# Moving the loads of the sorted rows of the expert blocks from SyncE's queue to ScalarE's

## The chip, the cores and the metric

The kernel runs on one core of a Trainium2 chip. A core has five engines that run their own instruction streams and meet at semaphores: TensorE (PE; PEld is its weight load), VectorE (DVE), ScalarE (ACT), GpSimd (POOL) and SyncE (SP). Transfers between HBM and on-chip memory are issued by an engine's sequencer into a queue of that engine and carried by 16 DMA engines. The metric is the device time in microseconds.

## The reference, cut to what matters

The model is one layer with three parts: cross attention from 4 x 128 latent rows to 4 x 2048 context rows, a linear attention, and a mixture of experts. The change is in the last part:

```python
shared = jax.nn.silu(flat @ sg) * (flat @ su) @ sd
probs = jax.nn.softmax(flat @ router_w, axis=-1)
topk_p, topk_i = jax.lax.top_k(probs, K_TOP)          # 2 of 8 experts
h = jax.nn.silu(jnp.einsum('nd,edf->nef', flat, wg)) * jnp.einsum('nd,edf->nef', flat, wu)
eo = jnp.einsum('nef,efd->ned', h, wd)
routed = jnp.einsum('ned,ne->nd', eo, cw)
```

There are 512 tokens of 512 numbers, 8 experts and two chosen experts a token, all in float32. Each expert has three matrices of 512 x 512: gate, up and down.

## The kernel before, in words

**Sorting.** After the router has chosen, every token is written twice into `row_scratch` in HBM by indirect DMAs of GpSimd (line 1560), at the place of its expert. The rows then lie in 15 blocks of 128 (`BLOCKS`): one for each expert, and seven more for experts with over 128 tokens. An expert of these seven is read from `owner` at run time (`find_expert`).

**One block.** Block j loads its 128 rows (`load_rows(j)`, 256 KB, three buffers `rows[:, j % 3]`, which the profile calls row_room), turns them on TensorE (line 1787), splits them on ScalarE and VectorE into a rounded high part (`rows_high`, line 1588) and a low part (`rows_low`, line 1651), and multiplies them with gate and up in three products each (lines 1782 to 1784) and with down in one (line 1894). The result goes to ScalarE (line 1628, y_out) and by a store on ScalarE's queue (line 1631, 256 KB) to `y_scratch`. Each weight matrix is a load of 1 MB on SyncE's queue (`load_unit`, line 1514, for gate and up; `load_down`, line 1519). Gate and up are split by `split_high` on ScalarE (line 1582) and `split_low` on VectorE (line 1647) before TensorE may use them.

**Loop of TensorE.** Pass j of its loop does gate(j), with the turns of hidden(j-1) between; then up(j), with the turns of rows(j+1) between; then down(j-1). At the head of up(j) it waits for the landing of rows(j+1):

```python
pe.wait_ge(split_lo, v + 1)
if j + 1 < BLOCKS:
    pe.wait_ge(rows_landed[(j + 1) % 3], 16 * ((j + 1) // 3 + 1))
```

**Order on SyncE.** The loop of SyncE goes gate(j), up(j), rows(j), down(j). The load of down(j) waits until the down product of block j-3 is done (`e_down_done`), so that what follows it in the order is issued when a pass of TensorE ends. From that moment on SyncE issues down(i+1), gate(i+2), up(i+2) and rows(i+2) in one group, where i is the pass that begins.

**Order on ScalarE.** In pass j: `split_high` of gate(j+1), the copy ht (line 1611), silu (line 1616), `rows_high(j+1)`, `split_high` of up(j+1), y_out (line 1628), the store (line 1631).

Of the kernel before, what the change touches and what calls it, by code (L numbers as in the profile page):

```python
# [13 lines left out]
P = 128  # L14
BATCH = 4
# [32 lines left out]
BLOCKS = EXPERTS + EXTRAS  # L48
# [1358 lines left out]
def experts(nc, d, keep):  # L1407
    with ExitStack() as ctx:
# [3 lines left out]
        def sem(name):  # L1412
            return ctx.enter_context(nc.semaphore(name))
# [12 lines left out]
        rows = keep["attn_early"].rearrange("p a (t n) -> p (a t) n", n=DIM)  # L1426
# [52 lines left out]
        scattered = sem("scattered")  # L1479
        rows_landed = [sem(f"rows_landed{i}") for i in range(3)]  # L1480
        rows_turned = sem("rows_turned")
# [23 lines left out]
        def unit_of(j, w):  # L1505
            return 3 + 2 * j + w
# [3 lines left out]
        @block.sync  # L1510
        def _(sp):
            def load_unit(v, expert):
                sp.wait_ge(split_lo, v - 3)
                sp.dma_start(raw[v % 4], d[WEIGHTS[(v - 3) % 2]][expert]).then_inc(raw_landed[v % 4], 16)

            def load_down(j, expert):
                if j >= 3:
                    sp.wait_ge(e_down_done, j - 2)
                sp.dma_start(down[j % 3], d["down"][expert]).then_inc(down_landed[j % 3], 16)

            def load_rows(j):
                if j >= 3:
                    sp.wait_ge(rows_turned, j - 2)
                sp.dma_start(rows[:, j % 3, :], d["row_scratch"][j * P:(j + 1) * P, :]).then_inc(rows_landed[j % 3], 16)

            expert_of = {j: j + 1 for j in range(EXPERTS)}

            def find_expert(j):
                if j >= EXPERTS:
                    s = j - EXPERTS  # L1530
                    expert_of[j] = sp.value_load(owner[0:1, s:s + 1], min_val=1, max_val=EXPERTS)

            load_unit(unit_of(0, UP), 1)
            load_unit(unit_of(1, GATE), 2)
            load_down(1, 2)
            load_unit(unit_of(1, UP), 2)
            load_unit(unit_of(2, GATE), 3)
            sp.wait_ge(scattered, 16 * 2 * BATCH)
            load_rows(0)
            load_rows(1)  # L1540
            sp.wait_ge(owner_ready, 1)
            for j in range(2, BLOCKS):
                if j > 2:
                    find_expert(j)
                    load_unit(unit_of(j, GATE), expert_of[j])
                load_unit(unit_of(j, UP), expert_of[j])
                load_rows(j)
                load_down(j, expert_of[j])
            for b in range(BATCH):
                sp.wait_ge(out_ready, b + 1)  # L1550
                sp.dma_start(d["out"][b], y[:, b, :]).then_inc(y_stored, 16)
            sp.wait_ge(y_stored, 16 * BATCH)
# [16 lines left out]
        @block.scalar  # L1569
        def _(act):  # L1570
            def split_high(v):
                act.wait_ge(raw_landed[v % 4], 16 * (v // 4 + 1))
                if v == 4:
                    act.wait_ge(gate_up_done, KT)
                elif v == 5:
                    act.wait_ge(gate_up_done, KT)
                elif v == 6:
                    act.wait_ge(shared_done, BATCH)
                elif v >= 7:

                    act.wait_ge(up_done if (v - 7) % 2 else gate_done, (v - 7) // 2 + 1)
                nc.scalar.activation(w_hi[v % 4], raw[v % 4], ACT.Copy).then_inc(split_hi, 1)

            def rows_high(j):
                act.wait_ge(rows_turned, j + 1)
                if j >= 2:
                    act.wait_ge(up_done, j - 1)
                nc.scalar.activation(rt_hi[:, j % 2], ps_rows, ACT.Copy).then_inc(rt_hi_ready, 1)

            nc.scalar.activation(routed[:], routed[:], ACT.Exp).then_inc(exp_ready, 1)  # L1590
            split_high(1)
            split_high(2)
            split_high(3)
            for f in range(KT):
                act.wait_ge(gate_up_done, f + 1)
                if f >= 2:
                    act.wait_ge(hidden_ready, f - 1)
                nc.scalar.activation(silu[:, f % 2, :], ps_gate[:, f % 2, :], ACT.Silu).then_inc(silu_ready, 1)
                act.wait_ge(hidden_ready, f + 1)
                nc.scalar.activation(h_hi[:, f, :], hidden[:, f % 2, :], ACT.Copy).then_inc(h_hi_ready, 1)  # L1600
            split_high(4)
            rows_high(0)

            for j in range(BLOCKS + 1):
                if j + 1 < BLOCKS:
                    split_high(unit_of(j + 1, GATE))
                if j >= 1:
                    act.wait_ge(h_turned, j)
                    if j >= 3:
                        act.wait_ge(e_down_done, j - 2)  # L1610
                    nc.scalar.activation(ht[:, (j - 1) % 2], ps_turn, ACT.Copy).then_inc(ht_ready, 1)
                if j < BLOCKS:
                    act.wait_ge(gate_done, j + 1)
                    if j >= 2:
                        act.wait_ge(e_hidden_ready, j - 1)
                    nc.scalar.activation(silu[:, j % 2, :], ps_gate[:, 0, :], ACT.Silu).then_inc(e_silu_ready, 1)
                if j + 1 < BLOCKS:
                    rows_high(j + 1)
                    split_high(unit_of(j + 1, UP))
                if j == 5:  # L1620
                    act.wait_ge(shares_turned, 1)
                    for i in range(LATE):
                        nc.scalar.activation(by_row[:, i], ps_shares[:, i], ACT.Copy).then_inc(by_row_ready, 1)
                if j >= 1:
                    act.wait_ge(e_down_done, j)
                    if j >= 3:
                        act.wait_ge(e_stored[(j - 1) % 2], 16 * ((j - 1) // 2))
                    nc.scalar.activation(y_out[:, (j - 1) % 2, :], ps_y[:, (j - 1) % 2, :], ACT.Copy).then_inc(y_copied, 1)
                if 1 <= j <= BLOCKS - LATE:
                    act.wait_ge(y_copied, j)  # L1630
                    nc.scalar.dma_start(d["y_scratch"][(j - 1) * P:j * P, :], y_out[:, (j - 1) % 2, :]).then_inc(e_stored[(j - 1) % 2], 16)
# [410 lines left out]
```

## Time and profile before

| what | value |
|---|---|
| median of 3 runs | 1424.73 us |
| the runs | 1422.96, 1424.73, 1426.99 us |
| span of the profiled execution | 1426.5 us |
| run nearest to that span | 1426.99 us, 0.5 us over it |
| TensorE busy | 1379.3 us, 97% of the span |
| mean granted TensorE clock | 0.993 |

The expert part is the last 208 us of the span: its first matmul starts at 1218 us. Its 15 blocks lie between 1254 and 1411 us. A pass of TensorE can be told in the profile by its y_out on ScalarE (line 1628), which starts when the down product at the end of a pass is done. The three buffers that take gate and up in turn go by the names up_raw, down_raw, late_room and gate_raw, and down goes to wo_room and late_room: the names are those of their earlier use.

### The profile page before, as it was taken

The page shows a single profiled execution, that of the slowest core. Times are in us where ns is not written, and L with a number is a line of the kernel's source. Part 1 is how long each engine was busy: PE and PEld are TensorE (multiplying, and loading weights), DVE is VectorE, ACT ScalarE, POOL GpSimd, SP SyncE. Part 2 cuts the span into 40 slices and gives each one's busy share as a digit, 9 for nine tenths or more (in the row PEclk, how much of TensorE's full clock was granted, in tenths as well). Part 3 has the DMA queues.
Part 4 walks back from the last instruction along what each step waited for, and adds up shares of the span by engine and source line. Part 5 has one row for each costly group of instructions (what it writes and reads, how often), then busy time and mean ns, then how long its engine had stood idle before and what let it go on. Part 6 is the DMA issues. An engine that isn't in the chain of part 4 may idle for free. (4 is left out here: it accounts for less than half of the span.)

```text
span 1426.5 us, 23291 instructions
## 1 busy us (share of the span) xinstructions
PE 1379.3 (97%) x8758; PEld 1128.3 (79%) x8758; DVE 852.6 (60%) x1422; ACT 795.9 (56%) x1237; POOL 832.1 (58%) x721
## 2 busy tenths in 40 slices
PE   5899999999999999999999999999999998999998
PEld 3578888888888888888888888888888576866654
DVE  6355656566665556666556566556555666657554
ACT  3356656666656666566666566666556413346552
POOL 3267767777767777767777677777666443200002
PEclk9999999999999999999999999999999999899999
DMA  6567776666676676666676756667688435569984
GB/s 239 188 112 132 115 138 104 126 117 134 117 137 119 111 130 115 131 129 119 111 131 114 138 111 130 126 118 122 118 179 125 148 126 184 205 242 347 369 312 146
DMA packets 115230, 218.08 MB, mean 153 GB/s; under 512 B 13360, under 2 KB 49200, under 8 KB 108976
## 3 DMA queue, kind: packets, MB, share of 16 engines
q1 hardware_dynamic: 111968, 209.00, 65.6%
q0 software_dynamic: 1280, 4.20, 0.9%
q10 hardware_dynamic: 1872, 3.41, 0.6%
q8 instruction: 70, 1.15, 0.4%
q14 instruction: 40, 0.33, 0.1%
HBM read 132.67 MB, written 16.78 MB: 105 GB/s over the span
## 5 line engine op out<-in xcount | busy, mean ns | idle before, releaser
L608 POOL TENSOR_TENSOR p_parts<-probs,p_parts 128x512 fp32r<-128x512 f32 x256 | 340.6, 1349 | 248.3 <-ACT p_parts L666 248.3
L666 ACT ACTIVATE p_parts<-probs 128x512 fp32r<-128x512 f32 x256 | 147.7, 625 | 237.7 <-PE banks L976 237.6
L792 DVE TENSOR_TENSOR probs<-banks,probs 128x1024 f32<-128x1024 f32 x128 | 156.7, 1224 | 146.1 <-ACT probs L672 146.1
L696 ACT ACTIVATE probs<-probs 128x1024 f32<-128x1024 f32 x128 | 135.9, 1061 | 140.3 <-POOL probs L615 140.3
L928 PE MATMUL banks<-wv_hi,x_hi 128*128 128x512 f32 x512 | 207.3, 405 | 4.6 <-PEq L170 4.6
L929 PE MATMUL banks<-wv_lo,x_hi 128*128 128x512 f32 x512 | 201.9, 394 | 0.0
L943 PE MATMUL banks<-x_hi,wk_hi 128*128 128x512 f32 x512 | 201.8, 394 | 0.0
L930 PE MATMUL banks<-wv_hi,x_lo 128*128 128x512 f32 x512 | 200.7, 392 | 0.0
L945 PE MATMUL banks<-x_hi,wk_lo 128*128 128x512 f32 x512 | 199.7, 390 | 0.0
L944 PE MATMUL banks<-x_lo,wk_hi 128*128 128x512 f32 x512 | 199.4, 389 | 0.0
L972 PE MATMUL banks<-p_parts,v_hi 128*65 128x128 f32 x1024 | 191.8, 224 | 0.0
L976 PE MATMUL banks<-p_parts,v_hi 128*65 128x128 f32 x1024 | 191.1, 223 | 0.0
L974 PE MATMUL banks<-p_parts,v_lo 128*64 128x128 f32 x1024 | 191.0, 223 | 0.0
L615 POOL TENSOR_SCALAR probs<-probs 128x1024 f32<-128x1024 f32 x128 | 156.8, 1225 | 15.9 <-DVE probs L792 11.5
L912 PE MATMUL banks<-queries,keys 128*128 128x256 f32 x1024 | 149.2, 288 | 0.8 <-DMA keys<-wo_room 0.8
L974 PEld LDWEIGHTS banks<-p_parts,v_lo 128*64 128x64 f32 x1024 | 138.9, 136 | 11.8 <-issue 0.6
L972 PEld LDWEIGHTS banks<-p_parts,v_hi 128*65 128x65 f32 x1024 | 139.6, 136 | 5.3 <-issue 0.5
L976 PEld LDWEIGHTS banks<-p_parts,v_hi 128*65 128x65 f32 x1024 | 139.2, 136 | 0.0
L672 ACT ACTIVATE probs<-banks 128x1024 f32<-128x1024 f32 x128 | 128.8, 1006 | 4.6 <-PE banks L912 4.6
L912 PEld LDWEIGHTS banks<-queries,keys 128*128 128x128 f32 x1024 | 129.6, 189 | 1.6 <-DMA keys<-wo_room 1.5
L930 PEld LDWEIGHTS banks<-wv_hi,x_lo 128*128 128x128 f32 x512 | 96.6, 189 | 21.7
L928 PEld LDWEIGHTS banks<-wv_hi,x_hi 128*128 128x128 f32 x512 | 97.0, 189 | 19.8 <-issue 5.4
(296 smaller groups left out, 2683.6 us busy)
## 6 DMA issues: line engine op xcount, KB each, us to landing
queries<-q_scratch SPq DMA_DIRECT2D x256, 128.0 KB, 6.5
keys<-wo_room SPq DMA_DIRECT2D x128, 256.0 KB, 5.6
keys<-turned_odd SPq DMA_DIRECT2D x128, 256.0 KB, 5.6
row_room<-in_ctx SPq DMA_DIRECT2D x64, 256.0 KB, 6.4
wo_room<-in_down SPq DMA_DIRECT2D x10, 1024.0 KB, 7.9
late_room<-in_gate SPq DMA_DIRECT2D x8, 1024.0 KB, 8.7
gate_raw<-in_up SPq DMA_DIRECT2D x8, 1024.0 KB, 10.2
up_raw<-in_gate SPq DMA_DIRECT2D x7, 1024.0 KB, 7.9
```

What stands on the lines that cost most here:

```text
L608: nc.gpsimd.tensor_tensor(p_parts[:, 1, j, :], probs[:, pair % 2, j, :], p_parts[:, 0, j, :].bitcast(F32), ALU.subtract).then_inc(p_lo_rea ...
L615: nc.gpsimd.tensor_scalar(mine, mine, CLIP / SCALE, -CLIP / SCALE, ALU.min, ALU.max).then_inc(clipped, 1)
L912: mm = nc.tensor.matmul(ps_s[:, j, i], keys[:, slot, 2 * (pair % 2) + j, i * P:(i + 1) * P], queries[:, pair % QUERY_SLOTS, j], start=True ...
L928: nc.tensor.matmul(out, x_hi[:, buf, k, cols], wv_hi[:, k, heads], start=(k == 0), stop=False)
L929: nc.tensor.matmul(out, x_hi[:, buf, k, cols], wv_lo[:, k, heads], start=False, stop=False)
L930: mm = nc.tensor.matmul(out, x_lo[:, buf, k, cols], wv_hi[:, k, heads], start=False, stop=(k == KT - 1))
L943: nc.tensor.matmul(ps_k, wk_hi[:, k, cols], x_hi[:, buf, k, :], start=(k == 0), stop=False)
L944: nc.tensor.matmul(ps_k, wk_hi[:, k, cols], x_lo[:, buf, k, :], start=False, stop=False)
L945: mm = nc.tensor.matmul(ps_k, wk_lo[:, k, cols], x_hi[:, buf, k, :], start=False, stop=(k == KT - 1))
L972: nc.tensor.matmul(sums[:, j, :], v_hi[:, i, 2 * m + j, :], p_parts[:, 0, j, cols], start=(i == 0), stop=False)
L974: nc.tensor.matmul(sums[0:DHEAD, j, :], v_lo[:, i, 2 * m + j, :], p_parts[:, 0, j, cols], start=False, stop=False)
L976: mm = nc.tensor.matmul(sums[:, j, :], v_hi[:, i, 2 * m + j, :], p_parts[:, 1, j, cols], start=False, stop=(i == ROW_TILES - 1))
```

## The change

The 15 loads of rows leave SyncE's queue. On ScalarE, rows 0, 1 and 2 are loaded after the last split of the shared part, behind a wait for the scatter (`scattered`) that SyncE held before. Rows(j+2) for j from 1 on are loaded at the end of `rows_high(j)`, which runs in pass j-1. Buffers, semaphores, sizes and all other orders stay.

```diff
-            def load_rows(j):
-                if j >= 3:
-                    sp.wait_ge(rows_turned, j - 2)
-                sp.dma_start(rows[:, j % 3, :], d["row_scratch"][j * P:(j + 1) * P, :]).then_inc(rows_landed[j % 3], 16)
...
-            sp.wait_ge(scattered, 16 * 2 * BATCH)
-            load_rows(0)
-            load_rows(1)
             sp.wait_ge(owner_ready, 1)
             for j in range(2, BLOCKS):
                 if j > 2:
                     find_expert(j)
                     load_unit(unit_of(j, GATE), expert_of[j])
                 load_unit(unit_of(j, UP), expert_of[j])
-                load_rows(j)
                 load_down(j, expert_of[j])
...
                 nc.scalar.activation(rt_hi[:, j % 2], ps_rows, ACT.Copy).then_inc(rt_hi_ready, 1)
+                if 1 <= j and j + 2 < BLOCKS:
+                    load_rows(j + 2)
+
+            def load_rows(j):
+                if j >= 3:
+                    act.wait_ge(rows_turned, j - 2)
+                nc.scalar.dma_start(rows[:, j % 3, :], d["row_scratch"][j * P:(j + 1) * P, :]).then_inc(rows_landed[j % 3], 16)
...
             split_high(4)
+            act.wait_ge(scattered, 16 * 2 * BATCH)
+            for j in range(3):
+                load_rows(j)
             rows_high(0)
```

## Rows read from the trace of the kernel before

**Rows 1.** The page's first line.

```profile
span 1426.5 us, 23291 instructions
```

**Rows 2.** Chain that ended last, in order of time: start us, us, what.

```profile
1285.51 11.83 DMA row_room<-row_scratch
...
1346.66 11.08 DMA up_raw<-in_gate
...
1359.71 2.30 DVE x_lo L1647
1362.10 0.47 PE ps_up L1782
```

**Rows 3.** Waits of TensorE between 1253 and 1405 us: total, times, longest.

```profile
PE ps_up L1782 <- DVE x_lo L1647: 3.5, 1, 3.5
...
PE ps_up L1782 <- DMA row_room<-row_scratch: 2.5, 3, 1.1
```

**Rows 4.** Passes 3, 4, 8, 10, 13: length, busy PE/PEld/DVE/ACT/POOL, clock, DMA share, GB/s.

```profile
1283.83:1293.66 9.83, 9.83 (x41) 6.54 (x40) 5.95 (x5) 6.00 (x7) 0.00 (x0) 1.00 0.95 352
1293.66:1304.39 10.73, 10.07 (x41) 6.54 (x40) 10.45 (x19) 6.00 (x7) 0.00 (x0) 1.00 0.97 385
1334.76:1345.57 10.81, 10.07 (x41) 6.54 (x40) 5.95 (x5) 6.00 (x6) 0.00 (x0) 1.00 0.98 369
...
1355.41:1370.62 15.21, 11.67 (x41) 7.62 (x40) 5.96 (x5) 5.87 (x7) 0.00 (x0) 0.89 0.74 272
1390.35:1401.51 11.16, 10.09 (x41) 6.54 (x40) 5.97 (x5) 6.00 (x7) 0.00 (x0) 1.00 0.49 175
```

**Rows 5.** SyncE in order of time, first and last issue of pass 9's group.

```profile
1345.57 0.33 SPq L1519 DMA_DIRECT2D wo_room<-in_down  x1
...
1347.77 1.54 SPq L1524 DMA_DIRECT2D row_room<-row_scratch  x1
```

**Rows 6.** Line 1524, issue to landing: the 15 loads, then that of 1347.77 alone.

```profile
DMA to landing us min/median/max: 2.6/9.9/14.2
...
DMA to landing us min/median/max: 14.2/14.2/14.2
```

**Rows 7.** Line 1631, issue to landing: the 13 stores, then the last alone.

```profile
DMA to landing us min/median/max: 2.0/8.2/10.6
...
DMA to landing us min/median/max: 2.0/2.0/2.0
```

**Rows 8.** ScalarE in order of time, pass 3: start, us, line, idle before.

```profile
1283.83 0.60 ACT L1628 ACTIVATE row_room<-ps_y 128x512 f32<-128x512 f32 x1 [1.04 <-PE ps_y L1894]
1284.45 0.33 ACTq L1631 DMA_DIRECT2D y_scratch<-row_room  x1
1284.88 1.92 ACT L1582 ACTIVATE w_hi<-late_room 128x2048 fp32r<-128x2048 f32 x1 [0.46 <-ACT row_room L1628]
1287.02 0.60 ACT L1611 ACTIVATE ht<-ps_up 128x512 f32<-128x512 f32 x1 [0.22 <-PE ps_up L1787]
...
1290.22 0.60 ACT L1588 ACTIVATE rt_hi<-ps_gate 128x512 fp32r<-128x512 f32 x1 [2.11 <-PE ps_gate L1787]
1290.72 1.90 ACT L1582 ACTIVATE x_hi<-gate_raw 128x2048 fp32r<-128x2048 f32 x1
```

**Rows 9.** VectorE in order of time, end of pass 3.

```profile
1290.17 0.69 DVE L1760 TENSOR_TENSOR hidden<-ps_up,silu 128x512 f32<-128x512 f32 x1 [1.05 <-PE ps_up L1784]
...
1292.65 2.29 DVE L1647 TENSOR_TENSOR x_hi<-gate_raw,x_hi 128x2048 fp32r<-128x2048 f32 x1 [1.11 <-ACT x_hi L1582]
```

**Rows 10.** SyncE, then TensorE, in order of time where the blocks begin.

```profile
1249.24 0.80 SPq L1524 DMA_DIRECT2D row_room<-row_scratch  x2
1250.14 0.37 SPq L1514 DMA_DIRECT2D gate_raw<-in_up  x1
...
1253.97 0.60 PE L1787 MATMUL ps_gate<-ident,row_room 128*128 128x128 f32 x4
```

## The prediction, made before the changed kernel was run

> **What bounds the kernel now.** I read the table of passes first, then the chain of waits, the waits of TensorE, and the landings of the loads that they name. Up to 1249 us the change touches nothing, so only the passes matter. Pass 3 takes 9.83 us and TensorE is busy for all of it: without a stall a pass is bound by TensorE [rows 4]. Passes 4, 8, 10 and 13 take 10.73, 10.81, 15.21 and 11.16 us, which is 0.90, 0.98, 5.38 and 1.33 us more, 8.59 us in all. (Pass 5 is longer too, by the turns of the shares, TensorE work that stays.)
>
> Who is late in these four? In pass 4 the chain shows a load of rows of 11.83 us, ending at 1297.34 [rows 2]; two more links of this kind belong to passes 8 and 13, and TensorE's waits count the three as its own [rows 3]. In pass 10 both views name something else: the split of x_lo on VectorE, ending at 1362.01, just ahead of TensorE's start at 1362.10 [rows 2, 3]. The code says otherwise. Up(10) waits for the split of up(10), while the x_lo of 1359.71 is gate(11), which nobody needs yet. Its other wait is rows(11): issued at 1347.77 [rows 5], landed 14.2 us later [rows 6], at 1361.97. So the fourth stall is the rows as well, and the row of VectorE a coincidence. Of its 5.38 us some 3.5 are the wait [rows 3]; the granted clock of 0.89 [rows 4] means about 0.22 of 15.21 us at 1.2 in place of 2.4 GHz, some 1.7 us lost, after TensorE had stood idle.
>
> Why are they late? SyncE issues down, gate, up and rows in one group as a pass begins; rows are last, 2.20 us behind the first [rows 5], with 3 MB ahead of them in their own queue. TensorE wants them about 12.8 us after the group begins: 9.83, and some 3 of the next pass, whose gate part ends at about 1358.5 in pass 10 (1362.10 less the wait of 3.5). That leaves 10.6 us from their issue. They take 9.9 us in the median and 14.2 at worst [rows 6], so the margin is 0.7 us in the median and negative at times.
>
> **The change part by part.**
>
> *Rows 3 to 14, earlier and in another queue.* The new issue stands behind rt_hi, at 1290.22 in pass 3 [rows 8], 6.4 us into the pass; it is rows(6), which SyncE issues when pass 4 begins or later. The use is at the head of up(5): 3.4 left of pass 3, 9.8 of pass 4, 3 of pass 5, so 16.2 us. What does a transfer of this size take in ScalarE's queue? The stores are the same 256 KB: 2.0 us alone, 8.2 in the median and 10.6 at worst beside the weights [rows 7]. Even the 14.2 us of the old queue would be in time. So all four stalls lose their cause: -8.59 us.
>
> *The weights, next in line.* With the stalls gone, the passes ask for more bytes a microsecond. A pass moves 3 MB of weights and two times 256 KB, 3.67 MB. Pass 3 shows 352 GB/s at a DMA share of 0.95 [rows 4], or 371 at full share: 9.9 us a pass against TensorE's 9.83. So the queue is just about full, and what counts is how late a gate load may be. The bytes are the same, and the rows move ahead by one group into the idle start, so the weights keep their landing times while TensorE comes earlier. The split of a gate starts 1.05 us into a pass [rows 8]; late by D, it shifts ht, which normally ends at 1287.62, while down can start only after up, at about 1290.0 (hidden starts at 1290.17 behind it [rows 9]). So D up to 2.4 us is free. Take the worst case, gate(11): it landed at 1346.66 + 11.08 = 1357.74 [rows 2]. Pass 10 would begin at 1355.41 - 1.88 = 1353.53, its split at 1354.58: D is 3.16, which costs 0.8 us. The other gates landed before their splits were due, and 2.4 us stand behind these margins; the stretch of pass 10 in which the queue ran dry (share 0.74 of 15.21 us [rows 4], about 4 us idle) is used up by the shift of the later passes. I take 1.3 us in all. Below nothing isn't possible; the upper end is the rival below.
>
> *Rows 0 to 2.* SyncE issues rows(0) at 1249.24, and the first weight load follows at 1250.14 [rows 10], so rows(0) had the engines to itself and landed in 2.6 us [rows 6], at 1251.8; TensorE turned it at 1253.97 [rows 10], a margin of 2.1. Now a 1 MB load, waiting only for a split that ends about then, leaves SyncE some 0.2 us behind rows(0). Between 2.6 us and the stores' 8.2, that is, a stall of 0 to 3.5 us. As rows(0) is still first, I stay near the low end: 0.3.
>
> *ScalarE's own time.* Twelve issues between rt_hi and the split of an up, 0.33 us each [rows 8]. There is no wait in front, so some of it may pass under rt_hi's 0.60 us; at worst 0.46, the gap around a store's issue. What is queued behind is the split of up, VectorE's low part (1292.65 to 1294.94 [rows 9]) and up(4), which starts 3 us into pass 4, at about 1296.7: a margin of 1.7 us. Also behind it is y_out, 1.03 us after the split ends [rows 8]. Cost 0, as long as an issue stays under about 1.4 us; if not, y_out and the store go late first. The three issues at the start lie in the wait for the scatter and for rows(0). The wait for the scatter blocks nothing on ScalarE, since its next work needs rows(0).
>
> *SyncE.* It loses 15 issues and a wait. Its next instruction in each pass waits for the down product anyway, so this gains nothing.
>
> **Sum.** 1426.5 - 8.59 + 1.3 + 0.3 = 1419.5 us of span [rows 1]; 0.5 us outside the span, if the profiled execution is the run of 1426.99, makes 1420.0. The median before is 2.3 us under that run. If the runs differ by these stalls, the time after stays 1420.0; if they differ elsewhere, it is 1417.7. I take 1419.4, a little nearer to the first, since landings that scatter from 2.6 to 14.2 us are the most variable thing that I see. That is 0.37% under 1424.73.
>
> **The rivals.**
>
> *The weights take the place of the rows.* For it: DMA shares of 0.95 to 0.98 in the stalled passes and before them [rows 4]; no byte is saved. If the queue's pace is 352 GB/s and no more, a pass needs 10.4 us; eleven passes lose 0.6 us each, 6.6, of which 2.4 are free: 4.2 in place of 1.3, so 1422.3. Against it: pass 4 moved 385 GB/s at 0.97. Beside this stands a rule of the Trainium skill (DMA: Bandwidth & Descriptors, section "Issuing engines are not separate DMA queues"): DMAs of all issuing engines run on the same 16 DMA engines and interleave, and another issuer saves only the sequencer's time. By that alone the change would bring nothing, 1424.7. The trace agrees with the interleaving (a store takes 2.0 us alone and 8.2 beside weights [rows 7]) but shows a late transfer behind others of its own queue, which the rule leaves out. Chance 0.24, with 1421.5 to 1425.
>
> *Rows(0) is late.* If it takes the 8.2 us of a store beside weights, it lands at 1257.4, 3.5 us late, and a lowered clock may cost 1.5 more as in pass 10: 1419.4 + 4.7 = 1424.1. Against it: at 1249.24 nothing is queued ahead. Chance 0.07.
>
> *The rows are no earlier.* The change would do nothing if the new loads needed over 16.2 us; nothing in this queue took over 10.6 [rows 7]. Chance 0.03, 1424.7.
>
> *ScalarE is held by its issues: slower.* SyncE's issue of rows took 1.54 us in the full queue [rows 5] against 0.33. An issue that holds ScalarE for over 1.7 us delays the split of up past up's start, once a pass. Twelve issues of 3 us would cost 12 x 1.3 or some 16 us, 1435. Against it: the stores' issues, in equally busy moments, take 0.33 [rows 8]. Chance 0.05.
>
> **How the numbers follow.** My forecast has 0.61. The likeliest time is 1419.4, its own range 1417.4 to 1421.5. The bound of 0.3% is 4.3 us, about what a measurement of this kernel can tell from no change: 1420.5 and 1429.0. Of the forecast's 0.61 about 0.47 lies under 1420.5, and of the weights' rival some 0.04: faster 0.51, slower 0.06, same 0.43. The range, 1417.2 to 1424.3, leaves out the slower rival, part of the two that end near 1424.5, and a little at the low end.
>
> **What would show it.** Right: no wait of TensorE for rows; rows issued 5 us earlier and landing in 5 to 11 us; passes of 9.8 to 9.9 us but for pass 5; at most one or two passes longer, and those by a late gate split; splits of up at most 0.5 us later in a pass. Wrong: passes over 10 us with ScalarE waiting for up_raw or late_room (the weights); a gap of TensorE before its first turn at 1254 (rows(0)); long issues on ScalarE.

## The result, and the profile after

The changed kernel takes 1422.95 us in the median of 22 runs (1419.54 to 1426.35), the kernel before beside it 1424.82 us (1422.78 to 1431.22). The ratio is 0.998, with a 95% interval of 0.9973 to 0.9988: faster by 0.2%, which is 1.7 to 3.8 us by the interval and 1.9 us between the medians, where 5.3 us (0.37%) were forecast. The time lies inside the stated range, and the gain is under the bound of 0.3%. The profiled execution has a span of 1419.0 us and a time of 1420.77, so some 1.8 us lie outside its span; over the 22 runs that difference is 1.70 to 2.89 us. One run of after_third below took 7881.52 us, and it counts neither in that kernel's median nor in its ratio.

The page of the changed kernel: its span, the two queues of SyncE (q1) and ScalarE (q10), and the chain by engine.

```profile
span 1419.0 us, 23291 instructions
...
q1 hardware_dynamic: 109808, 205.07, 64.9%
q10 hardware_dynamic: 4032, 7.34, 1.4%
...
PE 12%; DVE 1%; ACT 0%; issue 0%; DVEq 0%; ACTq 0%
```

3.9 MB have moved from one queue to the other (15 x 256 KB), and no transfer is left on the chain. The passes 3, 4, 5, 8, 10 and 13 of the changed kernel, with the columns of [rows 4]:

```profile
1284.23:1294.07 9.84, 9.84 (x41) 6.54 (x40) 5.96 (x5) 6.00 (x7) 0.00 (x0) 1.00 0.93 338
1294.07:1303.90 9.83, 9.79 (x40) 6.17 (x38) 9.54 (x19) 5.88 (x7) 0.00 (x0) 1.00 1.00 394
1303.90:1315.06 11.16, 11.06 (x49) 7.73 (x50) 7.80 (x6) 6.97 (x9) 0.00 (x0) 1.00 0.96 351
1334.73:1344.56 9.83, 9.83 (x41) 6.55 (x40) 5.95 (x5) 5.99 (x7) 0.00 (x0) 1.00 1.01 388
1354.39:1364.23 9.84, 9.84 (x41) 6.54 (x40) 5.96 (x5) 5.88 (x7) 0.00 (x0) 1.00 1.01 414
1383.89:1393.73 9.84, 9.84 (x41) 6.54 (x40) 5.96 (x5) 6.00 (x7) 0.00 (x0) 1.00 0.48 168
```

All four stalls of [rows 4] are gone: passes 4, 8, 10 and 13 take 9.83 or 9.84 us, the length of the unstalled pass. In passes 4, 8 and 10 the DMA share is now 1.00 to 1.01 and the bytes a second are higher than in [rows 4], so the queue did deliver what TensorE asked for. Pass 5 is the exception: 11.16 us, where the kernel before has 10.70 (1304.39 to 1315.09).

What TensorE waits for between 1250 and 1420 us (total, times, longest):

```profile
PE ps_gate L1783 <- DVE rt_lo L1652: 2.8, 2, 1.4
PE ps_y L1839 <- ACT row_room L1629: 1.1, 2, 0.8
```

Both rows of [rows 3] have disappeared: the one that named the rows, and the one that named x_lo on VectorE, though the change does not touch the split that writes x_lo. That is what one expects if the second, too, was a wait for rows.

The 15 loads of rows from issue to landing, and ScalarE around one of them in pass 3 (answer to [rows 6] and [rows 8]):

```profile
DMA to landing us min/median/max: 2.5/7.0/9.6
```

```profile
1290.63 0.60 ACT L1579 ACTIVATE rt_hi<-ps_gate 128x512 fp32r<-128x512 f32 x1 [2.12 <-PE ps_gate L1788]
1290.64 0.33 ACTq L1586 DMA_DIRECT2D row_room<-row_scratch  x1
1291.12 1.90 ACT L1573 ACTIVATE x_hi<-gate_raw 128x2048 fp32r<-128x2048 f32 x1
```

The issue starts 0.01 us after rt_hi and ends under it. The split of up starts 0.49 us after rt_hi, where the kernel before has 0.50 [rows 8]: the issue costs ScalarE nothing.

### The profile page after: what moved, and what is told of

Read it like the earlier page. It is cut to its first block and busy times, and to the rows that moved or that the text cites. A ratio compares the mean times of both kernels' runs of the same rounds, so it can differ in the third digit from the quotient of the medians.

```text
span 1419.0 us, 23291 instructions
## 1 busy us (share of the span) xinstructions
PE 1378.0 (97%) x8758; PEld 1128.3 (80%) x8758; DVE 852.3 (60%) x1422; ACT 795.9 (56%) x1237; POOL 832.1 (59%) x721
```

## The experiments

The theories. **S**: the stalls of the kernel before differ from execution to execution, and the trace of it was one with many. **G**: they are as large each time, and the changed kernel gives the gain back. **W**: in typical executions it gives it back to late weights. **V**: its blocks are at TensorE's floor, and what differs lies outside them. Times below are medians; each group of experiments has runs of the kernel before beside it, with medians of 1426.42 to 1426.49 us; beside the result above it is 1424.82.

One table serves all: four stretches of each trace, worked out from the start of the first expert matmul (of ps_gate, near 1218 us), of y_out(0), of y_out(14), and the span. The 0.87 us of the shares' turns in pass 5 belong to each.

| trace | first matmul at | to y_out(0) | y_out(0) to (14) | to the end | median of the runs |
|---|---|---|---|---|---|
| before | 1218.0 | 55.97 | 144.80 | 7.67 | 1424.82 |
| before_again1 | 1219.5 | 55.66 | 141.03 | 7.67 | |
| before_again2 | 1218.5 | 55.70 | 141.10 | 7.66 | |
| after | 1218.5 | 55.88 | 136.62 | 8.03 | 1422.95 |
| after_again | 1217.9 | 56.06 | 136.58 | 9.95 | 1422.88 |
| after_third | 1216.8 | 56.03 | 136.60 | 10.03 | 1422.34 |
| queue_late | 1215.8 | 55.88 | 136.98 | 9.58 | 1422.42 |
| rows_first | 1217.6 | 56.06 | 136.61 | 7.66 | 1423.04 |
| down_later | 1220.6 | 55.69 | 136.61 | 8.05 | 1420.45 |
| light_before | 1218.7 | 55.65 | 136.57 | 7.66 | 1421.95 |
| light_after | 1219.1 | 55.75 | 136.60 | 8.03 | 1422.25 |
| shares_spread | 1221.9 | 55.80 | 136.16 | 8.03 | 1422.90 |
| shares_and_down | 1216.4 | 55.99 | 136.16 | 8.04 | 1421.69 |
| rows_in_four | 1220.8 | 60.74 | 137.52 | 9.94 | 1430.17 |

**The kernel before, twice more.** No edit.

> The kernel before, unchanged, for another trace. The first trace has stalls of 8.59 us in passes 4, 8, 10 and 13, but the measured gain is 2 to 3.5 us. Theory S: that trace was a bad draw; in this one the passes from 2 to 13 are longer than 9.83 us by 2 to 5 us in all (the 0.87 of pass 5 left out), each by rows that land late. Theory G (the stalls are as large each time and the changed kernel gives the gain back somewhere): again 8 to 9 us.

> The kernel before once more, a third trace. Theory S: 2 to 5 us of stalls, in other passes than the first two traces show. Theory G: 8 to 9 us.

The stalled passes of before_again1 (columns as above):

```profile
1294.84:1305.62 10.78, 10.11 (x41) 6.55 (x40) 10.49 (x19) 6.01 (x7) 0.00 (x0) 1.00 0.99 377
1336.00:1346.50 10.50, 10.08 (x41) 6.54 (x40) 5.96 (x5) 6.00 (x6) 0.00 (x0) 1.00 0.98 377
1356.34:1367.64 11.30, 10.09 (x41) 6.55 (x40) 5.95 (x5) 6.00 (x7) 0.00 (x0) 1.00 0.96 362
1377.51:1389.10 11.59, 10.08 (x41) 6.53 (x40) 5.96 (x5) 5.88 (x6) 0.00 (x0) 1.00 0.94 352
```

TensorE's waits for rows in before_again1:

```profile
PE ps_up L1782 <- DMA row_room<-row_scratch: 3.8, 4, 1.5
```

And in before_again2:

```profile
PE ps_up L1782 <- DMA row_room<-row_scratch: 3.7, 4, 1.6
```

The stalls come to 0.95 + 0.67 + 1.47 + 1.76 = 4.85 us in the one and to 1.23 + 0.40 + 1.23 + 1.84 + 0.21 = 4.91 in the other. Each time the rows are late, by other amounts and in part in other passes: 4, 8, 10 and 13 in the first trace, 4, 8, 10 and 12 in before_again1, 4, 7, 9, 11 and 13 in before_again2. The 5.38 us of pass 10, of which 1.7 were a lowered clock, came in the first trace only. Theory S holds: the three traces give 8.59, 4.85 and 4.91 us. Their times, 1426.50 and 1425.57 us with spans of 1423.9 and 1423.0, lie 2.6 us over the span.

**The changed kernel, twice more.** No edit.

> The changed kernel once more, unchanged: a second trace and more times. The times of it (1419.5 to 1426.4 us) and of the kernel before (1422.8 to 1431.2) both spread over 7 to 8 us, and the first trace of it, with passes of 9.83 us throughout, has a span at the low end. Theory W (the stalls differ from execution to execution; what is left in the typical execution of the changed kernel is late weights): this trace, if its span is 2 us or more over 1419.0, shows that excess as passes longer than 9.85 us between 1274 and 1403 us, with ScalarE waiting for up_raw or late_room. Theory V (what is left lies ahead of the blocks, in parts that the change does not touch): the blocks again take 129 us from pass 2 to the end of pass 14, and the excess stands before 1249 us.

> The changed kernel once more, as the yardstick for the three beside it, and a third trace of it. Theory V: passes 2 to 13 at 9.83 us but for pass 5 at 11.14 to 11.16, whatever the span is; 1422.9 us in the median.

1422.88 us with a ratio of 0.9976 (0.9966 to 0.9986), and 1422.34 us with 0.9973 (0.9962 to 0.9983). In both traces the blocks take what the first one shows, 136.58 and 136.60 us, with passes of 9.83 us but for pass 5, though the spans are 1420.5 and 1419.5. Theory V: the blocks do not vary any more. What varies is the moment at which the expert part begins and, unforeseen, the end of the program. One part of the former is a stretch of lowered clock near 1112 us, which the first trace has (length, engines, clock, DMA share, GB/s):

```profile
1112.20:1115.60 3.40, 3.37 (x28) 3.40 (x29) 0.91 (x4) 1.26 (x2) 1.02 (x1) 0.50 1.01 369
```

and the trace of after_again has not:

```profile
1112.20:1115.60 3.40, 1.30 (x21) 1.33 (x22) 2.60 (x5) 0.28 (x1) 1.32 (x2) 1.00 1.05 386
```

**The queue alone.** Rows on ScalarE's queue, issued 1.0 us into a pass, where SyncE issued them 1.7 to 3.2 us into it. The store of y (256 KB) stands just ahead of them in the same queue.

```diff
                 nc.scalar.activation(rt_hi[:, j % 2], ps_rows, ACT.Copy).then_inc(rt_hi_ready, 1)
-                if 1 <= j and j + 2 < BLOCKS:
-                    load_rows(j + 2)
...
                     nc.scalar.dma_start(d["y_scratch"][(j - 1) * P:j * P, :], y_out[:, (j - 1) % 2, :]).then_inc(e_stored[(j - 1) % 2], 16)
+                if j + 3 < BLOCKS:
+                    load_rows(j + 3)
```

> The queue alone: rows on ScalarE's queue, but issued behind the store at the end of a pass, about when SyncE issued them before (rows(i+2) at about 1 us into pass i, where SyncE had 1.7 to 2.2). If the other queue is what helps, rows land 7 to 10 us after their issue, 2 to 4 us ahead of their use, and the time is that of the changed kernel, 1423 us. If the earlier issue is what helps, rows land as late as before, some 10 to 14 us after the issue, TensorE waits for rows in some passes, and the time is that of the kernel before, 1424.8 us.

1422.42 us, ratio 0.9976 (0.9965 to 0.9988): as fast as the changed kernel. But the landings of its rows after 1260 us say that it is closer to the edge:

```profile
DMA to landing us min/median/max: 2.7/10.4/12.4
```

One of them was late, TensorE waiting 0.6 us in pass 4:

```profile
PE ps_up L1783 <- DMA row_room<-row_scratch: 0.6, 1, 0.6
```

In the old queue the 12 loads after 1260 us took 10.8 us in the median and 14.2 at worst, so 10.4 and 12.4 are little better. The other queue does not make the transfer itself short beside full weight loads and behind a store. By these numbers the rows arrive in time mostly because they were issued 0.7 to 2.2 us earlier, no longer behind three waiting issues; no run tests the two apart.

**The order alone.** Rows stay on SyncE's queue, behind down and ahead of gate and up.

```diff
             for j in range(2, BLOCKS):
+                load_rows(j)
                 if j > 2:
                     find_expert(j)
                     load_unit(unit_of(j, GATE), expert_of[j])
                 load_unit(unit_of(j, UP), expert_of[j])
-                load_rows(j)
                 load_down(j, expert_of[j])
```

> The order alone: rows stay on SyncE's queue, but stand right behind down in each group, ahead of gate and up, so that 1 MB is ahead of them and not 3 MB. If only the place in the order of transfers matters, the rows land 5 to 9 us after the issue, no stall of rows is left, and the time is that of the changed kernel, 1423 us, within 1 us. If a queue of their own matters, the time stays at 1424 to 1425 us. Gate lands 0.7 us later than before, which theory W prices at up to 0.7 us in passes where the gate is late already.

1423.04 us, ratio 0.9975 (0.9963 to 0.9987), and blocks of 136.61 us. The landings after 1260 us:

```profile
DMA to landing us min/median/max: 5.9/8.1/9.3
```

So the same gain can be had on SyncE's queue by moving one line. What helps is that gate and up are no longer ahead of the rows.

**Less to load.** In both kernels each down matrix of the blocks is loaded to its first half only.

```diff
-                sp.dma_start(down[j % 3], d["down"][expert]).then_inc(down_landed[j % 3], 16)
+                sp.dma_start(down[j % 3][:, 0:2, :], d["down"][expert][:, 0:2, :]).then_inc(down_landed[j % 3], 16)
```

> The kernel before with only the first half of each down matrix of the blocks loaded (512 KB in place of 1 MB; the second half keeps what its buffer held, so the output is not the reference's). A pass then moves 3.1 MB in place of 3.7 MB and the queue runs dry in each pass. If the stalls of the rows come from a full queue, they vanish: passes of 9.83 us, and a time 2 to 3.5 us under the kernel before, equal to the changed kernel. If they come from the order or from the scatter's memory itself, the time stays.

> The changed kernel with only the first half of each down matrix of the blocks loaded (512 KB; the output is not the reference's). Theory W (typical executions of the changed kernel still wait for late weights): the time falls by 2 us or more to 1420 to 1421 us and its spread shrinks. Theory V (the blocks are at TensorE's floor already, and the spread comes from ahead of them): it falls by no more than the 0.45 us that pass 5 is longer by, 1422 to 1423 us on the same chip as the changed kernel's 1422.9, with the same spread.

Passes 3, 4 and 5 of light_before:

```profile
1284.22:1294.05 9.83, 9.83 (x41) 6.55 (x40) 5.96 (x5) 6.00 (x6) 0.00 (x0) 1.00 0.89 323
1294.05:1303.89 9.84, 9.80 (x40) 6.16 (x38) 9.56 (x19) 6.01 (x7) 0.00 (x0) 1.00 0.88 319
1303.89:1315.01 11.12, 11.02 (x49) 7.71 (x50) 7.79 (x6) 6.97 (x8) 0.00 (x0) 1.00 0.80 293
```

With 512 KB less in a pass no rows are late, in the old order and queue: 136.57 us for the blocks, 1421.95 us, ratio 0.9966 (0.9952 to 0.9979). So the stalls come from the bytes in the queue. The edit takes the same 512 KB from the bytes of a pass and from those ahead of the rows, whose loads after 1260 us now land after 8.9 us in the median (10.8 in the kernel before), so by itself it does not tell which of the two counts. rows_first moves as many bytes in a pass as the kernel before, with 1 MB ahead of the rows in place of 3, and there too no rows are late: what is ahead of them is enough to explain the stalls. light_after (1422.25 us, 0.9977, 0.9963 to 0.9991) is no faster than the changed kernel, and its blocks take the same 136.60 us: the changed kernel loses nothing to late weights. And pass 5 keeps its 11.12 us, so what it is longer by isn't a load either.

**Gate loads not held by down.** The changed kernel with down one place later on SyncE.

```diff
                 load_unit(unit_of(j, UP), expert_of[j])
-                load_down(j, expert_of[j])
+                if j > 2:
+                    load_down(j - 1, expert_of[j - 1])
+            load_down(BLOCKS - 1, expert_of[BLOCKS - 1])
```

> The changed kernel with one more edit: on SyncE down(j-1) is loaded behind gate(j) and up(j), so that the gate loads are no longer held by the wait of a down load; gate(i+3) is issued 5 us into pass i, where gate(i+2) was issued at the head of pass i. A gate has 15 us from issue to split in place of 11. Theory W: the late weights go, every execution is near the floor, 1419.5 to 1421 us in the median, and the spread of the times shrinks to 3 us or less. Theory V: nothing changes, 1422 to 1423.5 us with the same spread of 7 us.

ScalarE's waits between 1270 and 1395 us in the changed kernel name late gate loads:

```profile
ACT x_lo L1573 <- DMA up_raw<-in_gate: 3.1, 4, 1.0
...
ACT w_hi L1573 <- DMA late_room<-in_gate: 1.4, 3, 0.5
```

In down_later the same splits wait for ScalarE's own y_out and store alone, 0.45 us each, as in every unstalled pass:

```profile
ACT w_hi L1575 <- ACT row_room L1631: 2.7, 6, 0.5
ACT x_lo L1575 <- ACT row_room L1631: 2.7, 6, 0.5
```

So the edit does what it says. The blocks still take 136.61 us, as before it, because those waits were hidden. The median is 1420.45 us all the same, ratio 0.9965 (0.9952 to 0.9979), 2.4 us under after_again beside it, with times from 1417.81 to 1425.01. The trace gives theory W no place for these 2.4 us, though it is one of the longer executions (1422.70 us). Its end is 1.9 us shorter than that of after_again (8.05 against 9.95), but the changed kernel's own traces differ as much there; whether that is where the median falls is not shown. The next runs put theory W to the test.

**The shares in four pieces,** alone and with down later.

```diff
-                if j == 3:
-                    late_shares()
+                if j == 0:
+                    late_numbers()
+                if j < BATCH:
+                    late_share(j)
```

`late_numbers` is the wait and the two row numbers of `late_shares`, `late_share(b)` the three operations of its loop for one b.

> The changed kernel with VectorE's work on the shares of the late blocks, 5.2 us in one piece at the end of pass 3, cut into four pieces of 1.3 us at the ends of passes 0 to 3. Every trace with no stall in pass 4 has pass 5 at 11.13 to 11.17 us, the traces with a stall in pass 4 have it at 10.71 to 10.74. Theory D (the piece of VectorE makes the low part of rows(5) late, and the stall in pass 4 covered that before): pass 5 is 10.7 us, 0.4 us are gained in the blocks. Theory L (late weights of pass 5): it stays at 11.1 us, as it does when less is loaded. On the clock 0.4 us is at the edge of what the medians can tell: 1422.5 us.

> The changed kernel with both edits: the shares in four pieces, and down(j-1) loaded behind gate(j) and up(j). Against shares_spread it differs by the order of the down loads alone. Theory V: the blocks take the same 136.2 us from y_out(0) to y_out(14) in both, and the lower median of the first kernel with later down loads (1420.5 against 1422.4 to 1423.0 of its neighbours) was the spread ahead of the blocks: the two medians agree within 1 us. Theory W (weights are late in executions that no trace has caught): this one is 1.5 us or more under shares_spread again.

VectorE of the changed kernel at the end of pass 4, behind the piece of shares:

```profile
1300.47 2.28 DVE L1648 TENSOR_TENSOR x_lo<-up_raw,x_lo 128x2048 fp32r<-128x2048 f32 x1
1302.67 0.68 DVE L1761 TENSOR_TENSOR hidden<-ps_up,silu 128x512 f32<-128x512 f32 x1
1303.27 0.68 DVE L1652 TENSOR_TENSOR rt_lo<-ps_gate,rt_hi 128x512 fp32r<-128x512 f32 x1
```

TensorE's weight load waits for it:

```profile
PEld ps_gate L1783 <- DVE rt_lo L1652: 1.0, 1, 1.0
```

rt_lo ends at 1303.95, and gate(5) starts at 1304.00. In pass 5 of shares_spread:

```profile
1307.24:1317.94 10.70, 10.70 (x49) 7.42 (x48) 6.83 (x5) 6.97 (x8) 0.00 (x0) 1.00 0.97 370
```

Theory D: pass 5 falls from 11.14 to 10.70 us and the blocks to 136.16. In the kernel before, the 0.90 us that TensorE lost in pass 4 covered the late VectorE; the changed kernel uncovered it. The other traces agree: where pass 4 is stalled (the three of the kernel before, and queue_late) pass 5 takes 10.70 to 10.74 us, and where it is not and the shares are in one piece, 11.12 us or more. On the clock, 1422.90 us (0.9976, 0.9965 to 0.9987) doesn't show the 0.45. shares_and_down has 1421.69 us (0.9968, 0.9957 to 0.9979), 1.2 us under shares_spread, with the same 136.16 us in the blocks: between the two expectations. The order of the down loads has the two lowest medians, but no trace shows it to gain anything, and the intervals overlap. That stays open. No version here is shown to beat the changed kernel.

**Four issues for one.** Each load of rows as four of 32 rows.

```diff
-                nc.scalar.dma_start(rows[:, j % 3, :], d["row_scratch"][j * P:(j + 1) * P, :]).then_inc(rows_landed[j % 3], 16)
+                for c in range(4):
+                    nc.scalar.dma_start(rows[32 * c:32 * c + 32, j % 3, :], d["row_scratch"][j * P + 32 * c:j * P + 32 * c + 32, :]).then_inc(rows_landed[j % 3], 16)
```

TensorE's waits for `rows_landed` are four times as high.

> The changed kernel with each load of rows cut into four loads of 32 rows, so that ScalarE issues four where it issued one, 1.3 us in place of 0.33 between the split of the rows and the split of up. My margins: 1.4 us before y_out is late, 1.7 before TensorE waits. If one issue passes under the running rt_hi (0.60 us), four take 0.8 to 0.9 us more than it, the split of up starts that much later, passes stay at 9.83 us and the time at 1422.9. If issues of ScalarE are on the path, each pass from 0 to 11 is longer by up to 1 us, 10 us or more in all, 1433 us.

1430.17 us, ratio 1.002 (1.0007 to 1.0033): 7.8 us slower than the changed kernel beside it (after_third). ScalarE in an ordinary pass:

```profile
1297.36 0.60 ACT L1579 ACTIVATE rt_hi<-ps_gate 128x512 fp32r<-128x512 f32 x1 [2.11 <-PE ps_gate L1789]
1297.37 1.73 ACTq L1587 DMA_DIRECT2D row_room<-row_scratch  x4
1299.20 1.91 ACT L1573 ACTIVATE x_hi<-gate_raw 128x2048 fp32r<-128x2048 f32 x1 [1.24 <-issue]
1301.02 0.58 ACT L1630 ACTIVATE row_room<-ps_y 128x512 f32<-128x512 f32 x1
```

The split of up starts 1.84 us after rt_hi, 1.35 later than with one issue (0.8 to 0.9 were expected: behind the first, an issue takes 0.44 us and not 0.33). The ordinary passes stay at 9.83 us all the same. The loss is elsewhere. At the start ScalarE issues twelve loads in a row:

```profile
1251.43 5.80 ACTq L1587 DMA_DIRECT2D row_room<-row_scratch  x12
```

The stretch to y_out(0) is 4.7 us longer than in after_third (60.74 against 56.03). TensorE waits there twice where the changed kernel does not:

```profile
PE ps_up L1784 <- DVE w_lo L1649: 1.3, 1, 1.3
PE ps_gate L1789 <- DMA row_room<-row_scratch: 0.8, 1, 0.8
```

The 0.8 us are rows(0), whose four parts now land beside weight loads. The 1.3 us are the low part of up(1), whose split on ScalarE stands behind the four issues of pass 0. The granted clock is lower, too: 0.93 from the first turn to y_out(0), where the changed kernel has 1.00, with a stretch at 0.50 (the level of 1.2 GHz) from 1262 to 1264 us, after TensorE had waited 0.8 us for the rows and 1.4 for rt_lo. The blocks lose 0.9 us, in pass 5 (12.55 us). The end is no loss of this edit: it takes 9.94 us, and after_again and after_third have 9.95 and 10.03. So the trace shows some 5.6 of the 7.8 us, and the rest stays open.

## Why the prediction was right, and where its sizes were off

**The range: held, in part by luck.** 1422.95 us lies above the forecast's own range (1417.4 to 1421.5), and inside that of the weights' rival (1421.5 to 1425), whose mechanism no trace shows. The stated range reached that far for rivals that did not come. A gain of over 0.3%, the outcome with the largest chance, did not come either.

**What bounds the kernel: right.** Passes are bound by TensorE at 9.83 us, and all four stalls were rows that came late, the one that two views put on VectorE among them. rows_first and light_before show why: too many bytes ahead of them.

**Rows earlier and in another queue: right.** New loads land 7.0 us after the issue in the median and 9.6 at worst, far inside 16.2 us. Not one is late from pass 1 on. But the queue was not needed for it (rows_first, 1423.04 us, against 1422.88 for the changed kernel beside it). That agrees with what the Trainium skill says (DMA: Bandwidth & Descriptors, section "Issuing engines are not separate DMA queues"): transfers of all issuing engines interleave on the same 16 DMA engines. What the prediction's rival drew from it, no gain at all, did not come, since the order and the moment of issue count.

**The sum: the term of -8.59 us was mis-sized.** It came from one execution. Two more traces measure 4.85 and 4.91 us. Between the two profiled executions the sum held (a span of 1419.5 us forecast, 1419.0 measured); between the medians it did not. The 0.5 us put outside the span rested on the run that happened to be near it. The 93 runs of the kernel before beside the experiments have 1.73 to 2.92 us there, so the profiled execution was not the run of 1426.99 but one of 1428.2 to 1429.4, in the upper part of 1422.8 to 1431.2. I had seen that the median lay lower, and that the landings scatter, and still let the stalls of a bad draw set the centre.

**Weights next in line: 1.3 us taken, 0.0 measured.** The lateness D of a gate load was there and was free, as worked out. In pass 10 of the changed kernel, which starts at 1354.39:

```profile
1355.92 1.92 ACT L1573 ACTIVATE x_lo<-up_raw 128x2048 fp32r<-128x2048 f32 x1 [0.93 <-DMA up_raw<-in_gate]
1357.74 0.58 ACT L1612 ACTIVATE ht<-ps_up 128x512 f32<-128x512 f32 x1
```

The split starts 1.53 us into the pass in place of 1.05; the pass takes 9.84 us. The weights did not keep their landing times, as the prediction had it: this gate(11) landed just before 1355.92, where the kernel before has 1357.74, though pass 10 began only 1.0 us earlier. No gate was late by more than 0.6 us: the queue moved 388 to 414 GB/s in passes 4, 8 and 10, not the 371 that I worked with. The weights' rival is refuted by light_after and by the blocks of the three traces; the lower medians with down later are the one thing that it could still claim.

**Rows 0 to 2: 0.3 taken, about 0.2 found, but through rows(1) and not rows(0).** rows(0) landed in 2.5 us. rows(1), behind it and beside two weight loads, took 9.1 us from 1249.89, to 1259.0, and up(0) began at 1259.14. From the first turn to y_out(0) it is 20.22 us (1254.17 to 1274.39), before 20.02 (1253.97 to 1273.99).

**ScalarE's time: right.** One issue costs nothing, and 1.35 us of them cost an ordinary pass nothing, though up(1) at the start lost 1.3 us to four. The slower rival needed what no issue took.

**What the prediction did not have.** Pass 5 gives back 0.45 us: VectorE's shares were late all along, under a stall of TensorE. And the end of the program is longer. From y_out(14) on, all five traces in which SyncE loads the rows take 7.66 or 7.67 us; all nine in which ScalarE does take 8.03 to 10.03. In after_again the last store of the output lands after 3.9 us, and the window from 1415.7 us on holds an instruction packet beside it:

```profile
q1 hardware_dynamic: 291, 0.52, 29.7%
q8 instruction: 1, 0.02, 1.3%
issues: line engine op xcount, KB each, median us to landing
out_y<-y SPq DMA_DIRECT2D x1, 256.0 KB, 3.9
```

In the kernel before that window (from 1424 us on) holds none:

```profile
q1 hardware_dynamic: 289, 0.52, 56.2%
issues: line engine op xcount, KB each, median us to landing
out_y<-y SPq DMA_DIRECT2D x1, 256.0 KB, 2.0
```

All traces fit this. The four that end with 9.58 to 10.03 us (after_again, after_third, queue_late, rows_in_four) have one instruction packet in their last 5 us and a last store of 3.6 to 4.0 us; the other ten have none there. after, down_later and light_after have theirs between 5 and 8 us before the end, and the five traces in which SyncE loads the rows have none in the last 10 us. That a shorter instruction list on SyncE is what moves this fetch is argued, not shown, and the 0.4 us of the traces without a packet beside the last store have no explanation here.

**The account.** Stalls of 4.9 us, as in the two later traces, less 0.45 in pass 5, 0.2 at the start and 0.4 to 2.4 at the end, leave 1.9 to 3.9 us of span. The three sets of runs of the changed kernel measure 1.87, 3.54 and 4.15 us between the medians of the times. For the last two the medians of the spans differ by 3.0 and 3.5 us; the rest, some 0.6 us, lies outside the span, where the prediction expected no difference.

## What to carry to other kernels

Before a stall is priced, it is worth a look at a second trace: the landings of the rows scattered from 5.1 to 14.2 us in the first trace (after 1260 us), and here one execution had nearly twice the stalls of the next two. When several loads are issued in one group, the order is by deadline, not by the order of use in the code; here moving one line on the same queue was worth as much as another queue. A stall that is removed uncovers what it had covered, so each engine's own lateness in the stalled pass is to be checked as well (VectorE was busy for 10.45 of 10.73 us in pass 4 [rows 4], which should have been a warning).

## What the runs showed that was not expected

- A transfer of 256 KB in ScalarE's queue still takes 10.4 us in the median when it is issued behind a store and together with three weight loads on SyncE (queue_late), and 7.0 us when it is issued 6.4 us into the pass (after).
- Issues that follow each other on ScalarE take 0.44 us, a single one under a running instruction 0.33 (rows_in_four).
- The end of the program differs by 0.4 to 2.4 us with the engine that issued loads long before; the longer ends have an instruction packet beside the last store.
